# Splitting a projection into three bf16 parts: the rest goes to PSUM, and ScalarE makes the middle part

**Trace summary.** One profiled execution on the slowest core, in us unless ns is written; L12 is line 12 of the kernel. 1 busy time (PEld: TensorE's weight loads), 2 busy tenths in 40 slices (PEclk: granted clock), 3 DMA queues, 4 the chain that ended last, 5 costly groups with the idle time before them and its releaser, 6 DMA issues.

```text
span 233.8 us, 5527 instructions
## 1 busy us (share of the span) xinstructions
PE 196.9 (84%) x1734; PEld 148.3 (63%) x1734; DVE 168.7 (72%) x354; ACT 137.9 (59%) x311; POOL 71.8 (31%) x86
## 2 busy tenths in 40 slices
PE   0621898957699999999799979997999799999884
PEld 0500254634478877887588758875887588777774
DVE  7721865886637798779877987798779977843572
ACT  2200155946559478946794679476856785688050
POOL 4240001000344047405540474036412741245050
PEclk9999999988979999999999999999999999999999
DMA  5669564698715254526252535254525452010011
GB/s 140 208 170 219 133 185 125 192 301 250 188 39 140 79 140 126 142 80 181 79 137 79 147 114 137 79 137 123 137 79 137 123 137 79 1 48 0 3 45 46
DMA packets 28500, 28.66 MB, mean 123 GB/s; under 512 B 3410, under 2 KB 24582, under 8 KB 28486
## 3 DMA queue, kind: packets, MB, share of 16 engines
q1 hardware_dynamic: 27926, 26.66, 43.1%
q0 software_dynamic: 560, 1.84, 2.2%
HBM read 18.44 MB, written 9.91 MB: 121 GB/s over the span
## 4 chain that ended last, share of the span: by engine, by line
PE 59%; DVE 16%; DMA 10%; SPq 6%; issue 4%; ACT 4%; ACTq 0%; DVEq 0%
PE ps_ctx L450 12%; PE ps_down L476 11%; PE ps_exp L431 10%; PE ps_max L419 9%; DMA stack<-parts_dram 5%; DVE maxima L703 5%; PE ps_up L466 4%; PE ps_down L466 3%; DVE q_parts L695 3%; PE ps_up L399 2%; PE ps_turn L408 2%; SPq L203 2%; PE ps_turn L458 2%; DMA down_raw<-in_down_t 2%; DMA parts_dram<-q_parts 2%
## 5 line engine op out<-in xcount | busy, mean ns | idle before, releaser
L703 DVE TENSOR_REDUCE maxima<-ps_max 128x2 f32<-128x512 f32 x128 | 85.8, 682 | 37.0 <-PE ps_max L419 35.7
L613 ACT ACTIVATE probs<-ps_exp 128x512 f32<-128x512 f32 x128 | 75.6, 600 | 35.8 <-PE ps_exp L431 32.7
L419 PE MATMUL ps_max<-stack 97*128 97x256 bf16 x256 | 52.7, 290 | 11.5 <-DMA stack<-parts_dram 8.0
L431 PE MATMUL ps_exp<-stack 99*128 99x256 bf16 x256 | 52.0, 286 | 7.0 <-DMA stack<-neg_max_rows 4.4
L353 POOL TENSOR_TENSOR hid_lo<-hidden,hid_hi 128x512 fp32r<-128x512 f32 x29 | 37.0, 1277 | 37.3 <-ACT hid_hi L628 36.9
L419 PEld LDWEIGHTS ps_max<-stack 97*128 97x128 bf16 x256 | 25.0, 103 | 20.6 <-issue 9.8
L450 PE MATMUL ps_ctx<-probs,v_ones 128*32 128x256 f32 x512 | 36.6, 405 | 0.0
L431 PEld LDWEIGHTS ps_exp<-stack 99*128 99x128 bf16 x256 | 17.7, 100 | 24.0 <-issue 16.8
L476 PE MATMUL ps_down<-down_sign,hid_hi 128*128 128x256 f32 x112 | 30.9, 307 | 0.0
L476 PE MATMUL ps_down<-down_sign,hid_lo 128*128 128x256 f32 x112 | 28.1, 282 | 0.0
L360 POOL TENSOR_TENSOR out_all<-out_all,x_all (+1 forms) x7 | 8.9, 1271 | 59.1 <-DVE out_all L753 59.1
(11 more groups left out here) (70 smaller groups left out, 292.9 us busy)
## 6 DMA issues: line engine op xcount, KB each, us to landing
stack<-parts_dram SPq DMA_DIRECT2D x16, 384.0 KB
stack<-parts_dram SPq DMA_DIRECT2D x48, 128.0 KB
parts_dram<-q_parts SPq DMA_DIRECT2D x17, 192.0 KB, 2.1
parts_dram<-q_parts SPq DMA_DIRECT2D x17, 128.0 KB, 1.9
parts_dram<-q_parts SPq DMA_DIRECT2D x34, 64.0 KB, 1.8
out<-out_all POOLq DMA_DIRECT2D x7, 256.0 KB, 2.6
up_raw<-in_up_t SPq DMA_DIRECT2D x2, 512.0 KB, 3.4
down_raw<-in_down_t SPq DMA_DIRECT2D x2, 512.0 KB, 4.0
```

Source lines behind the costliest of these rows:

```text
L419: mm = nc.tensor.matmul(ps_max[h % 2][:, t * T:(t + 1) * T], stack[r][0:K_MASKED, QUERY, h, t * P:(t + 1) * P], stack[r][0:K_MASKED, KEY, ...
L431: mm = nc.tensor.matmul(ps_exp[h % 2][:, t * T:(t + 1) * T], stack[r][0:K_ALL, KEY, h, t * P:(t + 1) * P], stack[r][0:K_ALL, QUERY, h, :], ...
L613: nc.scalar.activation(probs[:, h, :], ps_exp[h % 2][:, :], ACT.Exp, scale=SCALE).then_inc(exp_done, 1)
L703: nc.vector.reduce_max(maxima[:, h // HALF, h % HALF, :], ps_max[h % 2][:, :].rearrange("p (t k) -> p t k", t=TT), AX_X).then_inc(maxed, 1)
```

**Timings so far.**

| what | value |
|---|---|
| time, median of 3 runs | 232.95 us |
| the profiled execution's own time | 235.46 us |
| its span | 233.8 us |
| TensorE matmuls busy | 196.9 us (84%) |
| VectorE busy | 168.7 us (72%) |
| ScalarE busy | 137.9 us (59%) |
| GpSimd busy | 71.8 us (31%) |
| VectorE cast to the middle part, L695 | 17 of them, shortest 273 ns, median 284 ns, mean 595 ns, longest 2044 ns |
| VectorE subtraction to the low part, L698 | 17 of them, 424 to 1130 ns, mean 513 ns |
| VectorE subtraction to the rest, L691 | 16 of them, 407 to 426 ns |
| ScalarE copy of 128 x 256 from `ps_up` to bf16, L597 | 16 of them, median 372 ns |
| ScalarE exponentials of steps 6 and 7, L613 | back to back, from 156.60 for 1.09 us |

**Task.**

```python
q = jnp.transpose(x, (0, 2, 1)) @ Wq.T          # x: 16 x 128 x 256, Wq: 128 x 128
qh = q.reshape(B, T, NH, dk).transpose(0, 2, 1, 3)   # NH = 8, dk = 16
scores = scale * jnp.einsum('bhqd,bhkd->bhqk', qh, qh)
logits = (scores * cmask + (1.0 - cmask) * NEG) * rmask
attn = jax.nn.softmax(logits, axis=-1)
ctx = jnp.einsum('bhqk,bhkd->bhqd', attn, qh)
out = ctx.transpose(0, 2, 1, 3).reshape(B, T, D) @ Wo.T      # and transposed back
hidden = jax.nn.relu(jnp.einsum('bsd,hd->bsh', out, sign(up_weight)) * up_scale)
result = x + jnp.einsum('bsh,dh->bsd', hidden, sign(down_weight)) * down_scale * output_scale
```

**Modification.** The f32 rest is no longer written to the SBUF tile `q_rest`, which is gone, but to the second half of the PSUM bank that holds q. ScalarE makes the middle part from there, after the exponential of step 6. VectorE makes the low part from the rest in PSUM and the middle part in SBUF. VectorE's cast is gone. TensorE waits for the low part, where it waited for the rest, before it writes to the bank again.

```diff
@@ -105,7 +105,6 @@
         x_masked = [sb(f"x_masked{i}", [P, T]) for i in range(2)]
         x_copy = [sb(f"x_copy{i}", [P, T]) for i in range(2)]
         q_parts = [sb(f"q_parts{i}", [P, 3, T], BF16) for i in range(2)]
-        q_rest = sb("q_rest", [P, T])
         stack = [sb(f"stack{i}", [P, 2, NH, T], BF16) for i in range(RING)]
         v_ones = [sb(f"v_ones{i}", [P, TT, NH, 32]) for i in range(RING)]
         maxima = sb("maxima", [P, 2, HALF, TT])
@@ -485,7 +484,7 @@
                 project_q(1, 1, ps_down)
                 project_v(0, 0)
                 project_v(1, 1)
-                pe.wait_ge(q_rest_done, 1)
+                pe.wait_ge(q_lo_done, 1)
                 project_q(2, 0, ps_up)
                 pe.wait_ge(ident_made, 1)
                 for h in range(NH):
@@ -526,7 +525,7 @@
                             turn_maxima(b1, 0)
                     if h == 5 and ahead:
 
-                        pe.wait_ge(q_rest_done, b3)
+                        pe.wait_ge(q_lo_done, b3)
                         if ffn and s.odd:
                             pe.wait_ge(relu_done, s.ffn(h)[0] * HT + HT)
                         project_q(b3, r3 % 2)
@@ -596,6 +595,10 @@
                     act.wait_ge(parts_stored[i], stores * 64)
                 nc.scalar.copy(q_parts[i][:, 1, :], bank[:, 0:T]).then_inc(q_hi_done, 1)
 
+            def q_middle(b, i, bank=ps_up):
+                act.wait_ge(q_rest_done, b + 1)
+                nc.scalar.copy(q_parts[i][:, 0, :], bank[:, T:2 * T]).then_inc(q_mid_done, 1)
+
             def values(b, r):
                 act.wait_ge(v_projected, b + 1)
                 nc.scalar.copy(v_ones[r][:, :, :, 0:DK],
@@ -630,6 +633,7 @@
             def slot(s, steps, before, ffn, ahead1, ahead):
                 b, r, _ = s.batch(0)
                 b2, r2, _ = s.batch(2)
+                b3, r3, _ = s.batch(3)
                 for h in steps:
                     exps(b, h)
                     if h == 3 and ahead1:
@@ -639,10 +643,11 @@
                     if h == 4 and ahead1:
                         copy_maxima(s.batch(1)[0], 0)
                     if h == 5 and ahead:
-                        b3, r3, _ = s.batch(3)
                         q_high(b3, r3 % 2, s.of_parity(3))
                     if h == 5 and before:
                         o_high(b - 1, ((r - 1) % RING) // 2, (r - 1) % 2)
+                    if h == 6 and ahead:
+                        q_middle(b3, r3 % 2)
                     if ffn:
                         pair, i, k = s.ffn(h)
                         if k - 1 in UP_AT:
@@ -670,10 +675,13 @@
 
             def first():
                 q_high(0, 0, None, ps_up)
+                q_middle(0, 0)
                 q_high(1, 1, None, ps_down)
+                q_middle(1, 1, ps_down)
                 values(0, 0)
                 values(1, 1)
                 q_high(2, 0, 1, ps_up)
+                q_middle(2, 0)
                 copy_maxima(0, 0)
 
             pipeline(act, first, slot, last)
@@ -681,21 +689,15 @@
 
         @block.vector
         def _(dve):
-            def split_projection(b, i, stages=(0, 1, 2), bank=ps_up):
+            def split_projection(b, i, stages=(0, 1), bank=ps_up):
 
                 if 0 in stages:
-                    if not (isinstance(b, int) and b == 0):
-
-                        dve.wait_ge(q_lo_done, b)
                     dve.wait_ge(q_hi_done, b + 1)
-                    nc.vector.tensor_tensor(q_rest[:, :], bank[:, 0:T], q_parts[i][:, 1, :],
+                    nc.vector.tensor_tensor(bank[:, T:2 * T], bank[:, 0:T], q_parts[i][:, 1, :],
                                             ALU.subtract).then_inc(q_rest_done, 1)
                 if 1 in stages:
-                    dve.wait_ge(q_rest_done, b + 1)
-                    nc.vector.tensor_copy(q_parts[i][:, 0, :], q_rest[:, :]).then_inc(q_mid_done, 1)
-                if 2 in stages:
                     dve.wait_ge(q_mid_done, b + 1)
-                    nc.vector.tensor_tensor(q_parts[i][:, 2, :], q_rest[:, :], q_parts[i][:, 0, :],
+                    nc.vector.tensor_tensor(q_parts[i][:, 2, :], bank[:, T:2 * T], q_parts[i][:, 0, :],
                                             ALU.subtract).then_inc(q_lo_done, 1)
 
             def maximum(b, h):
@@ -796,14 +798,12 @@
                         normalise(b - 1, 0)
                     if h == 3 and before:
                         normalise(b - 1, 1)
-                    if h == 6 and ahead:
-                        split_projection(b3, r3 % 2, (1,))
                     if ahead1 and h % HALF == HALF - 1:
                         split_maxima(b1, h // HALF, 1)
                     if h == 3 and before:
                         normalise(b - 1, 2)
                     if h == 6 and ahead:
-                        split_projection(b3, r3 % 2, (2,))
+                        split_projection(b3, r3 % 2, (1,))
                     if h == 3 and not s.odd and ffn:
                         scale_out(s.ffn(h)[0])
                 if isinstance(b, int) and b == 1:
```

**Outcome.** Run time went down by 3.0%.

| kernel | median | ratio to the kernel before, 95% interval |
|---|---|---|
| before | 233.19 us (6 runs) | |
| after | 226.62 us (6 runs, 225.64 to 227.87) | 0.9697 (0.966 to 0.9735) |

By the medians the change takes 6.57 us off the kernel, 2.8%; the ratio in the table says 3.0%, and its interval 2.65 to 3.4%. The profiled execution of after took 226.53 us with a span of 224.8 us. That of before was a long one of its kind (235.46 us), so the two spans differ by more, 9.0 us, than the medians do.

The account below looks back on a forecast made before the run. TensorE was taken to set the steady pace, except where it waits behind VectorE's stalled cast at even slot ends. 232.95 - 5.6 gave about 227.3 us, range 225.9 to 230.2; small gains and costs elsewhere were taken to offset.

Parts of the forecast that it names:

- The main cause: Even slot ends: VectorE's cast, 0.28 us in the median, takes 2.02 us beside GpSimd's products and copies; TensorE waits behind it.
- The price: Projection of q to context product: 5.26 against 6.74 us; 1.4 us for each of four stalled casts, 5.6 us together.
- the subtraction from PSUM: VectorE's remaining subtraction, reading PSUM, keeps its normal 0.42 us beside GpSimd's products; none of it is held up.
- ScalarE could take the copy: ScalarE's added copy, about 0.37 us a slot, ends before VectorE's sixth reduction, so VectorE should not wait.
- The feared way to a slower kernel: Wait moves to small splits; VectorE loses 0.4 us at 16 slots; about 239 us; chance 0.04 for slower by over 0.5%.
- The start: Latency-bound start of the kernel: earlier stores may give a few tenths of a us.

**Why the prediction was right.**

**The main cause.** At the end of each even slot, VectorE made the middle part of q with a cast from SBUF to SBUF at the same moment as GpSimd ran mask products and copies on SBUF tiles. Even slots are every second sequence's turn in the software pipeline, and a slot end here is the stretch from the projection of q to the second half of the context product. The cast, 0.28 us alone, took 1.1 to 2.0 us at four of the five such slot ends in the loop, and TensorE stood behind it: 5.4 us of its waits there were for VectorE's reductions and splits, and none are left after the change. The change takes the cast off VectorE and lets its subtraction read one operand from PSUM, and the time falls from 233.19 to 226.62 us (ratio 0.9697). That the meeting with GpSimd is the cause was shown from both sides. With VectorE still doing the cast but from PSUM, the ratio to the kernel before is 0.9691, as good as the change's. With VectorE's instructions left alone and GpSimd's products cut from 256 to 8 columns, it is 0.9701, and no cast took more than 295 ns. The Trainium skill has a rule that fits this: its page "SBUF — State Buffer", in "Who interferes with whom", says that VectorE and GpSimd share a pair of SBUF ports, that a VectorE instruction with two SBUF inputs contends with a GpSimd instruction that reads SBUF, that one in a two-port mode contends with GpSimd too, and that one with at most one SBUF input outside those modes does not. This case's traces agree: the subtraction to the low part took up to 2.18 us beside GpSimd's products with two SBUF operands, and never over 0.425 us with one of them in PSUM. The cast has only one input, so by this rule it would have to run in a two-port mode. That is not shown; all that the runs show is that it took 0.28 us from SBUF against 0.42 us from PSUM, and was held up only from SBUF.

**The price was read from slot ends, and came out a little low.** The prediction set a slot end without a held-up cast (5.26 us) against one with it (6.74 us), counted 1.4 us for each of four, and got 5.6 us. The five slot ends became 5.03 us, which is 1.70, 1.50, 1.71 and 1.50 us less at the four and 0.23 us less at the fifth, 6.64 us together. The medians differ by 6.57 us, and 3.0% of 233.19 us, from the ratio, is 7.1 us. What was off is the yardstick: the slot end of 5.26 us was not free of the effect. Its cast started 0.11 us ahead of GpSimd's product and took 0.28 us, but the low subtraction after it took 1.13 us instead of 0.42:

```profile
87.32 0.28 DVE L695 CAST q_parts<-q_rest 128x256 bf16<-128x256 f32 x1
...
87.43 0.69 POOL L323 TENSOR_TENSOR x_masked<-x_all,mask_all 128x256 f32 x1
...
87.64 1.13 DVE L698 TENSOR_TENSOR q_parts<-q_rest,q_parts 128x256 bf16<-128x256 f32 x1
```

The prediction also left out that, at two of the four, the low subtraction (0.78 us) and the second instruction of the small split (1.21 us) were held up on top of the cast. The predicted 227.3 us was 0.7 us too high.

**That the subtraction from PSUM would not be held up was right.** At the slot end near 152 us it took 0.41 us in the middle of a GpSimd product of 0.69 us.

**That ScalarE could take the copy without making VectorE wait was right, but it was not where the gain lay.** At that slot end the copy ran from 151.44 to 151.82, the reduction that VectorE was busy with ended after that, and VectorE's three waits for the middle part add up to 1.3 us in the whole kernel, none of them in the loop. Yet the kernel in which VectorE kept the cast, from PSUM, was as fast: at 0.42 us a cast VectorE had enough slack.

**The feared way to a slower kernel did not come.** The prediction feared that the hold-up would move to the small splits of the maxima, and that VectorE would lose 0.4 us to ScalarE in each of 16 slots (the trace has 14 slots with such a split of q). The splits are held up after the change, 0.53 to 0.88 us instead of 0.17 at all five slot ends. But at four of the five they were held up before too, 0.86 to 1.21 us, so little of this is new. It costs no time now, because VectorE is early by then: at the slot end near 152 us the split ends about 0.5 us before TensorE wants it. And VectorE doesn't wait for ScalarE's middle part in the loop.

**The start gave nothing that can be seen.** The prediction allowed a few tenths for it. The last projection of q ahead of the five slot ends starts at 74.08 us in the profile before and at 72.00 after. But in the profiles of the five other kernels that were run that point lies anywhere from 70.59 to 72.87, and at 71.33 in the one with VectorE's work of before and short GpSimd products. The 2.1 us between the two profiles are most likely the scatter of single executions: the profiled one of before took 235.46 us, 2.3 us more than the median of its kernel.

**Half of the change gives less than half of the gain.** With ScalarE making the middle part and the rest left in SBUF, the ratio was 0.987, since the subtraction that stays then has two SBUF operands and was held up in the cast's place, by up to 1.7 us. TensorE's wait on the low part was not the main cost: with the earlier wait put back the ratio was 0.9874. The change in full with one unused cast from SBUF to SBUF added, 0.28 us alone and up to 2.04 us here, had 0.9887.

**What to carry to other kernels.**

When a VectorE instruction has a median far below its mean, as 0.28 against 0.60 us here, look in the timeline at what GpSimd runs beside the long ones, and price it by comparing a stretch of the chain with and without it, after checking that the yardstick stretch has no other long instruction. Then move an operand to PSUM where one is free anyway: even a slower instruction from there (0.42 against 0.28 us) was cheaper here than one that stands behind GpSimd. And every instruction of the group has to be looked at, as the next one with two SBUF operands can inherit the wait.

**What the runs showed of the hardware.**

- It mattered which engine started first. In the kernel before, the cast took 0.28 us where it started 0.11 us ahead of GpSimd's product and 1.13 to 2.04 us where it started 0.09 to 0.13 us behind. With two SBUF operands, the low subtraction that started 0.11 us ahead took 0.42 us, and GpSimd's product 0.83 us instead of 0.69.
- A VectorE instruction that starts about 0.1 us behind a GpSimd instruction can be held up by more than that one. At two of the four slot ends it stood until a row of four, 0.69, 0.41, 0.67 and 0.39 us without a pause, was over (2.01 to 2.18 us in all). At the other two it got in after the second (1.11 to 1.13 us for the cast, 1.25 to 1.26 us for the subtraction), and GpSimd's third instruction then took 0.78 to 0.80 us (behind the cast) or 0.93 us (behind the subtraction) instead of 0.67. What decides between the two is left open.
- Size does not protect: a split of 8 columns, 0.17 us alone, took 1.21 us when it started 0.08 us behind a GpSimd product of 1.27 us.
- The same cast of 128 x 256 f32 to bf16 on VectorE takes 0.284 us from SBUF and 0.416 us from PSUM when nothing holds it up.
